# Earlier starts at four stage boundaries of a layernorm, attention and LoRA layer on eight cores

## What was changed

It has four parts. (1) In stage 1 the end of `do_rows`, VectorE's wait for ScalarE and two small row operations, becomes `do_rows_b`, called after the normalization and K projection of the chunk before. (2) V's first input chunk is loaded in four pieces, and TensorE waits for them one by one, as each 8 of the 32 contraction steps begin. (3) The first slice of Q's weights has a buffer of its own from stage 1's end on, and its load is issued on GpSimd's list behind V's weights, once the transfers issued so far on SyncE's list have landed, and no longer at the start of `q_proj`. (4) The final phase's first input half is loaded in four pieces in the same way.

```diff
--- before.py
+++ after.py
@@ -280,7 +280,10 @@
                 a2 = ac.call("activation", rrow[0:1, :], rrow[0:1, :], AF.Exp,
                              scale=-0.5)
                 rowac[0] = a2
-                ve.wait(s_ac, a2)
+
+            def do_rows_b(tc):
+                ri = tc % 2
+                ve.wait(s_ac, rowac[0])
                 ve.wait(s_pe, rowpe[ri])
                 ve.call("tensor_scalar", nrow[ri][0:1, :], srow[ri][0:1, :], -1.0,
                         None, ALU.mult)
@@ -349,6 +352,7 @@
                     if post_hook is not None:
                         xpe[(tc - 1) % 3] = post_hook(tc - 1, xch[(tc - 1) % 3],
                                                       xttl[(tc - 1) % 3])
+                do_rows_b(tc)
                 if tc + 1 < nch:
                     load_chunk(tc + 1)
             do_tts(nch - 1)
@@ -397,8 +401,9 @@
 
             loadx(1)
             pall = [pk[0], pk[1], pk[2], pk[3], pv4[0], pv4[1], pv4[2], pv4[3]]
-            pe.waitd(xv[0])
             for dc in range(32):
+                if dc % 8 == 0:
+                    pe.waitd(xv0[dc // 8])
                 if dc % 4 == 0:
                     pe.waitd(wv_deps[dc // 4])
                 for b in range(8):
@@ -460,11 +465,10 @@
 
 
 
-    def q_proj(xqh0, xqh1, pk, kcs, ksn, kscr, aall, asb, lg):
+    def q_proj(xqh0, xqh1, wq0, gq0, pk, kcs, ksn, kscr, aall, asb, lg):
         with ExitStack() as ps:
             pp = ps.enter_context
-            wq = [pp(nc.sbuf_tensor(f"q_w{i}", [128, 32 * 128], BF16))
-                  for i in range(2)]
+            wq = [wq0, pp(nc.sbuf_tensor("q_w1", [128, 32 * 128], BF16))]
             xqh = [xqh0, xqh1]
             cd = [gd.dma(out=kcs[t][:], in_=i_cos_q[:, t * CH:(t + 1) * CH])
                   for t in range(2)]
@@ -476,9 +480,7 @@
             pdep = [0, 0, 0, 0]
             sdep = None
             rdep = 0
-            gv = [None, None]
-            gv[0] = gd.dma(out=wq[0][:].rearrange("p (a o) -> p a o", a=32),
-                           in_=fview(i_wqT)[:, :, 0:128])
+            gv = [gq0, None]
             for pr in range(NH // 2):
                 pvt = [0, 0]
                 for idx in range(2):
@@ -645,6 +647,8 @@
         ln_pass(i_xTkv, S, sc_xkv, "kv", hook=wk_hook, post_hook=k_hook)
         xqh0 = plk(nc.sbuf_tensor("q_x0", [128, 32 * CH], BF16))
         xqh1 = plk(nc.sbuf_tensor("q_x1", [128, 32 * CH], BF16))
+        wq0 = plk(nc.sbuf_tensor("q_w0", [128, 32 * 128], BF16))
+        gq0 = []
         with ExitStack() as psv:
             xp = [psv.enter_context(nc.sbuf_tensor("kv_x0", [128, 32 * CH], BF16))]
             gdf = gd.frontier()
@@ -656,14 +660,22 @@
                     out=wsb[:].rearrange("p (a o) -> p a o", a=32)[
                         :, piece * 4:(piece + 1) * 4, :],
                     in_=fview(i_wvT)[:, piece * 4:(piece + 1) * 4, :]))
-            xv0 = sy.dma(out=xp[0][:], in_=fview(sc_xkv)[:, :, 0:CH])
+            for d in sy.frontier():
+                gd.wait(*d)
+            gq0.append(gd.dma(out=wq0[:].rearrange("p (a o) -> p a o", a=32),
+                              in_=fview(i_wqT)[:, :, 0:128]))
+            xv0 = [sy.dma(
+                out=xp[0][:].rearrange("p (a t) -> p a t", a=32)[
+                    :, pc * 8:(pc + 1) * 8, :],
+                in_=fview(sc_xkv)[:, pc * 8:(pc + 1) * 8, 0:CH])
+                for pc in range(4)]
             barrier(gd_front=gdf, sy_front=syf)
             kv_sweeps(wsb, kscr, pk, xp, xqh0, xqh1, wv_deps, xv0)
         aall = plk(nc.sbuf_tensor("lp_aall", [128, 32 * NRTOT], BF16))
         asb = plk(nc.sbuf_tensor("lp_as", [128, 32 * RANK], BF16))
         lg = []
         barrier()
-        q_proj(xqh0, xqh1, pk, kcs, ksn, kscr, aall, asb, lg)
+        q_proj(xqh0, xqh1, wq0, gq0, pk, kcs, ksn, kscr, aall, asb, lg)
         barrier()
         lora_pre(xqh0, xqh1, aall, asb, lg)
     syf_q = sy.frontier()
@@ -680,8 +692,10 @@
             pl = pp(nc.psum_tensor("f_pl", [128, CH], F32))
             pls = pp(nc.psum_tensor("f_pls", [RANK, CH], F32))
 
-            xv = [[sy.dma(out=xq[:].rearrange("p (a t) -> p a t", a=32)[:, :, 0:CH],
-                          in_=fview(sc_xkv)[:, :, 3 * CH:4 * CH])],
+            xv = [[sy.dma(out=xq[:].rearrange("p (a t) -> p a t", a=32)[
+                              :, pc * 8:(pc + 1) * 8, 0:CH],
+                          in_=fview(sc_xkv)[:, pc * 8:(pc + 1) * 8, 3 * CH:4 * CH])
+                   for pc in range(4)],
                   [sy.dma(out=xq[:].rearrange("p (a t) -> p a t", a=32)[:, :, CH:2 * CH],
                           in_=fview(sc_xkv)[:, :, 7 * CH:8 * CH])]]
             bias = pp(nc.sbuf_tensor("f_bias", [128, D], F32))
@@ -735,9 +749,12 @@
                     pe.waitd(kv_[ki])
                     pe.waitd(bl_[ki])
                     pe.waitd(bs_[ki])
-                    pe.waitd(xv[tt // 4])
+                    if tt // 4 == 1 or oc > 0:
+                        pe.waitd(xv[tt // 4])
                     pe.wait(s_ve, pdep[par])
                     for dc in range(32):
+                        if oc == 0 and tt // 4 == 0 and dc % 8 == 0:
+                            pe.waitd(xv[0][dc // 8])
                         pe.call("matmul", pb[:],
                                 xq[:, dc * TOWN + (tt // 4) * CH + (tt % 4) * 128:
                                    dc * TOWN + (tt // 4) * CH + (tt % 4 + 1) * 128],
```

## The program it belongs to

```python
xn = _layernorm(x, axis=-1)
...
# attention
qkv = jnp.einsum('bsd,od->bso', xn, w_qkv)
...
q = _apply_rope(q, cos, sin); k = _apply_rope(k, cos, sin)
scores = jnp.einsum('bhqd,bhkd->bhqk', q, k) * scale      # causal
attn = jax.nn.softmax(scores, axis=-1)
out = jnp.einsum('bhqk,bhkd->bhqd', attn, v)
attn_out = jnp.einsum('bso,do->bsd', out, w_o)
...
# dense layer with a shared and a gated LoRA
ffn_out = xn @ kernel + bias + B_eff(A_eff(xn)) + B_shared(A_shared(xn))
...
return x + attn_out + ffn_out
```

## Baseline

| | before |
|---|---|
| time, median of 2 runs | 4550.27 us (4548.7 to 4551.84) |
| profiled execution, time | 4549.61 us |
| its span, slowest core (core 7) | 4548.1 us |
| spans of the 8 cores | 4487.5 to 4548.1 us |
| TensorE busy (matmul) | 3748.9 us, 82% |
| VectorE / ScalarE busy | 1427.8 us / 974.1 us |
| stage 1, first chunk to last K projection | about 0 to 826 us |
| V projection | about 826 to 1327 us |
| Q projection | about 1333 to 1885 us |
| attention | about 1970 to 3415 us |
| final phase | about 3899 to 4548 us |
| mean granted TensorE clock, core 7 | 0.908 of full speed |

### One profiled run, no edit

One profiled execution on the slowest core, in us unless ns is written; L12 is line 12 of the kernel. 1 busy time (PEld: TensorE's weight loads), 2 busy tenths in 40 slices (PEclk: granted clock), 3 DMA queues, 4 the chain that ended last, 5 costly groups with the idle time before them and its releaser, 6 DMA issues.

```text
span 4548.1 us, 46186 instructions; the slowest of 8 cores (4487.5 to 4548.1 us)
## 1 busy us (share of the span) xinstructions
PE 3748.9 (82%) x15376; PEld 1425.1 (31%) x15376; DVE 1427.8 (31%) x2642; ACT 974.1 (21%) x1041; POOL 564.4 (12%) x850
## 2 busy tenths in 40 slices
PE   3788878599977899877878787877788999498989
PEld 0233323244433344322222222222223444233334
DVE  0454446010001222125454545444542010022212
ACT  3111220000000000035556555655561000000000
POOL 1000000000001111022223222232220000000000
PEclk7899999799988999988888888888888999799999
DMA  9754442733339888311111111111116863657673
GB/s 141 126 127 95 88 91 87 154 96 94 93 37 95 83 84 91 40 37 42 42 36 45 42 40 38 41 46 36 42 41 103 130 108 71 154 115 133 132 138 91
DMA packets 448452, 377.94 MB, mean 83 GB/s; under 512 B 193248, under 2 KB 409056, under 8 KB 448096
## 3 DMA queue, kind: packets, MB, share of 16 engines
q0 software_dynamic: 280896, 223.94, 33.4%
q1 hardware_dynamic: 167328, 151.04, 10.9%
HBM read 453.52 MB, written 83.89 MB: 118 GB/s over the span
## 4 chain that ended last, share of the span: by engine, by line
PE 67%; DMA 15%; DVE 9%; issue 3%; ACT 3%; SPq 2%; DVEq 0%; POOL 0%; ACTq 0%; POOLq 0%
PE kp L86 24%; PE w_p L86 9%; PE a_av L86 8%; PE a_rw L81 7%; DMA q_w<-wqT 6%; PE f_p L86 6%; DMA f_at<-sc_at 5%; PE a_s L86 5%; DVE a_rc L81 5%; PE a_s L81 4%; SPq L111 2%; DMA lkv_x<-xTkv 2%; DVE f_s L81 1%; ACT lkv_q L81 1%; PE lp_pl L86 1%
## 5 line engine op out<-in xcount | busy, mean ns | idle before, releaser
L81 ACT ACTIVATE a_p<-a_s,p_btab 128x1024 bf16<-128x1024 f32 x768 | 814.0, 1111 | 1932.9 <-PE a_s L81 1932.9
L86 PE MATMUL f_p<-f_k,f_x 128*128 128x512 bf16 x2048 | 470.5, 389 | 103.9 <-DMA f_x<-sc_xkv 52.0
L86 PE MATMUL kp<-lkv_x,kv_w 128*128 128x512 bf16 x2025 | 460.2, 391 | 94.4 <-DVE lkv_x L81 72.1
L86 PE MATMUL kp<-q_x,q_w 128*128 128x512 bf16 x1984 | 447.6, 384 | 97.7 <-DMA q_w<-wqT 97.5
L81 DVE TENSOR_TENSOR a_w<-a_p 128x512 bf16<-128x512 bf16 x768 | 326.9, 426 | 581.9 <-ACT a_p L81 511.2
L86 PE MATMUL a_av<-a_p,a_v 128*128 128x512 bf16 x1536 | 482.3, 397 | 0.6 <-DVE a_p L81 0.5
L81 DVE CAST kscr<-kp 128x512 bf16<-128x512 f32 x188 | 122.4, 687 | 1077.4 <-PE kp L81 861.0
L86 PE MATMUL w_p<-w_w,p_attn 128*128 128x512 bf16 x1984 | 441.0, 380 | 10.8 <-DMA w_w<-woT 10.8
L81 PE MATMUL a_rw<-a_rc,p_onesf 1*128 1x512 f32 x128 | 120.5, 1038 | 293.3 <-DVE a_rc L81 293.3
L111 POOL DMA_DIRECT2D a_k<-sc_k x384 | 200.5, 524 | 1021.2 <-PE a_s L81 890.9
L86 PE MATMUL a_s<-a_q,a_k 128*128 128x512 bf16 x768 | 314.5, 409 | 13.4 <-DMA a_k<-sc_k 10.1
(11 more groups left out here) (95 smaller groups left out, 2320.2 us busy)
## 6 DMA issues: line engine op xcount, KB each, us to landing
lkv_x<-xTkv POOLq DMA_DIRECT2D x32, 1024.0 KB, 26.7
sc_xkv<-lkv_x SPq DMA_DIRECT2D x128, 256.0 KB, 4.1
q_w<-wqT POOLq DMA_DIRECT2D x32, 1024.0 KB, 14.5
w_w<-woT POOLq DMA_DIRECT2D x8, 4096.0 KB, 32.9
f_k<-kern POOLq DMA_DIRECT2D x8, 4096.0 KB, 39.0
a_k<-sc_k POOLq DMA_DIRECT2D x384, 64.0 KB, 2.2
a_v<-sc_v POOLq DMA_DIRECT2D x192, 128.0 KB, 2.8
kv_x<-sc_xkv SPq DMA_DIRECT2D x4, 4096.0 KB, 18.8
```

The costliest lines, as they stand in the source:

```text
L81: getattr(eng, m)(*aa, **kk).then_inc(s, st)
L86: getattr(eng, m)(*aa, **kk)
```

## Timing with the edit

Change in run time: -0.81%.

The changed kernel is 0.8% faster: the ratio of its time to that of the kernel before is 0.9919, with a 95% interval from 0.9889 to 0.9948, which on 4550.67 us is 37 us. Its profiled execution took 4515.1 us (4549.61 before).

A forecast was written before the change was run, and what follows sets the result against it. The prediction had TensorE standing still at four places for something issued too late: stage 1 -13, V -28, Q -21, final phase 0, in sum -62 us, giving 4488 us (1.4% less), range 4455 to 4522 us.

The forecast's parts named there:

- 13 us forecast: Stage 1: K projection starts 2.2 us earlier for 7 chunks, about -15 us; last chunk gives back some 2 us; net -13 us.
- 28 us forecast: V's start: first quarter lands after 11 to 15 us, later pieces in time; TensorE starts some 30 us earlier; net -28 us.
- a quarter of the transfer (30 us): V's first chunk: a quarter lands after 11 to 15 us, not 44, so TensorE starts some 30 us earlier.
- the 2 us forecast: V's start: the Q slice loaded beside V's first piece may cost 2 us of the some 30 us gained.
- 21 us forecast: Q's start: first slice, 23.9 us on the chain, is already there; second may be a few us late; -21 us.
- 0 forecast: Final phase: input wait shrinks, but third tile still starts at about 3974, awaiting attention rows; 0, at most -10 us.
- The way to a slower kernel: Attention: smaller gaps cost granted clock, 0.85 to 0.80; its 1445 us grow some 80 us, about 4570 us; over 2% slower: 0.03.

## Looking back

### Why the prediction came out as it did

**The outcome.** The change gains 37 us (0.8%), by the stages of the profiled executions: 18.8 us in stage 1, 9.0 us ahead of V with 2.8 us given back inside V, 14.1 us around Q, and nothing in the final phase. The forecast of 62 us less (4488 us) had the direction and the range right, and was too large. The main cause of what was gained is VectorE's order in stage 1: with the wait for ScalarE and two small row operations moved behind the normalization, TensorE's wait fell by 2.3 us per chunk, and the stage became 18.8 us shorter. The main cause of what is missing is V's input: the forecast gave its first piece a quarter of the transfer's time, but the piece landed 27.7 us after its issue on core 1, and TensorE started another 7.0 us after that. Part of the fit of the total is luck: the 5.8 us that stage 1 gave beyond the forecast nearly cancel the 6.9 us that were missing around Q.

**Stage 1: right, and larger than forecast (13 us forecast, 18.8 us measured).** The forecast took the wait alone, 2.2 us for 7 chunks less 2 us in the last. The wait was right in size: TensorE's idle time per chunk fell by 2.3 us (7.71 to 5.41), and the last chunk lost 2.3 us. It was counted once too often: the first of the seven K projections came no earlier (at 127.0 us before and 128.0 us after), behind some 14 us of idle time both times, which on core 0 ended with the load of K's weights. What made the stage gain more than forecast is that the first half of each K projection became shorter by 0.85 us (29.55 to 28.7 us from its first to its last weight load): after the shorter gap TensorE is back at 2.4 GHz sooner. Over the 13 us that begin with a K projection the granted clock was 0.81 before and 0.88 after, with 49 and 54 matmuls. By estimate from these shares, 4.9 and 3.1 us of the 13 are at 1.2 GHz, half speed, and half of the difference, 0.9 us, is time saved. With the few tenths left over, the chunk period went from 92.1 to 88.7 us. With this part of the change alone, six of the eight cores ended stage 1 at 790.7 to 797.0 us, against 796.1 us in the changed kernel. The Trainium skill, "TensorE: Matmul & The Clock Gate", section "What's actually happening", lists two states of the clock gate, a half-rate and a full-rate one. The traces before and after agree: matmuls of 512 columns start every 0.43 us right after a gap, and 31 of them take 6.69 us (0.216 us each) later on.

**V: the step that failed (28 us forecast, 9 us measured).** The forecast divided the transfer's 44 us by four and had TensorE start after 11 to 15 us. The 44 us were a mean over a transfer that shares the engines with V's weights at its beginning and not at its end. With the early Q slice undone, the four pieces landed 25.5, 30.3, 33.9 and 37.2 us after the first issue on core 1, and the last of V's weights 28 us after it; the first quarter took two thirds of the time. (In the changed kernel, where the Q slice also lies beside the later pieces, they landed after 27.7, 39.1, 48.0 and 55.8 us.) Of the 42.7 us gap, two parts were taken apart by runs.

- 6.6 us belong to SyncE's list. The barrier's release stands behind the issue of all four pieces, and the third and fourth issue kept SyncE for 17.5 and 10.9 us (core 1). With the barrier's release put ahead of pieces 2 to 4 the gap was 36.1 us, and TensorE started as piece 1 landed.
- 19.3 us belong to V's weights in flight. When, beyond that, half of the weights waited for piece 1, and the other half had landed before its issue, the piece landed after 5.5 to 8.8 us and the gap was 16.8 us, without a loss in the first chunk. Part of the 19.3 us, by estimate 2.8 us, may be the early Q slice's, which then also came only after piece 1. Against the 51.7 us before that is 34.9 us, about what the forecast wanted from a quarter of the transfer (30 us). The 16.8 us that remain are 9.6 us from the last K projection to the first issue, behind the stage's last stores on SyncE's list, and the piece's own landing.

The early Q slice costs 2.8 us of the gap (39.9 us without it), near the 2 us forecast; over the cores the gaps are 40.8 to 44.8 us with it and 37.6 to 43.3 us without. The Trainium skill, "DMA: Bandwidth & Descriptors", section "Queues, rings and completion order", says that each DMA engine takes turns, packet by packet, among the queues that hold work for it. The landing of 1 MB after 27.7 us beside the weights' queue, and after 5.5 to 8.8 us with no weights in flight, agrees with that.

**Q: right in kind (21 us forecast, 14.1 us in the profiled execution).** The gap ahead of Q fell from 26.8 to 4.4 us, as forecast. The Q projection itself was 8.3 us longer, and the early slice is not the reason: with the early slice alone the projection took 513.2 us, with the barrier's release moved 512.9 us, with half of V's weights held back 510.3 us, and with the final phase's attention rows loaded first 526.7 us; with the slice loaded late it took 517.3 to 522.9 us in three executions. The stage goes with the landing of its slices: from issue to landing the 30 later slices took 480 us in sum before, 498 us after, and 466 us with the early slice alone. What makes this sum change from one execution to the next was not found. From V's end to Q's end, the executions with the slice early gain between 6 and 35 us on those without.

**The final phase: right (0 forecast, 1.9 us longer).** The first tile began 36.6 us earlier, but with both accumulators full the third tile started at 76.9 us after the output projection, and before at 76.2 us. In both it follows the landing of the first attention rows, which VectorE needs, by 0.9 us. The forecast had this wait, and put it down to these rows' place behind 8 MB of input on SyncE's queue. A better place alone does not help: with the rows loaded ahead of the input, the input came so much later that the third tile started at 75.5 us.

**The way to a slower kernel did not come about.** It was that attention's clock falls as the gaps close. LoRA and attention took 1570.4 us, against 1569.3 us before.

### What to carry to other kernels

A load cut into pieces starts its consumer as early as hoped only if, as here, the first piece has the transfer engines to itself for a while and if nothing that the consumer needs, such as a barrier's release, stands behind the other pieces on the issuing engine's list; put the release behind piece 1, and let bulk loads that are needed later wait for it. Never take a piece's landing time as its share of the whole transfer's: read what else is in flight in the first microseconds. And an operation of a narrow chain that does not feed the next wide step belongs behind that step, where an engine has idle time; the gap that it leaves cost clock here as well.

### What the runs showed of the hardware

- Issuing a transfer is not always short for the issuing engine. A 4 MB transfer was issued in 0.4 us when no other bulk transfer was on SyncE's queue, but the third 1 MB piece right behind two others kept SyncE for 17.5 us, and everything behind it on the list waited. With half of V's weights held back, the four issues took 8.9 us together.
- A short gap can cost more than its length: 2.3 us less waiting gave 3.4 us per chunk, 0.85 us of it in the first half of the K projection, where the granted clock rose from 0.81 to 0.88 over 13 us.
- The same 2 MB slice of weights (1 MB as stored on chip) cost V 2.8 us when V's input came in pieces, and 10.9 us when V waited for one 4 MB transfer. The likely reason is that it is the end of that transfer that lies beside the slice: of four pieces, the slice moved the first landing by 2.2 us and the last by 18.6 us.
- 1 MB of V's input landed 25 to 28 us after its issue with four of V's 1 MB weight pieces (as stored, five on one core) in flight, and after 5.5 to 8.8 us with none.
- 1.25 MB put ahead of the final phase's input moved the first matmul back by 23 us, from 9.5 to 32.4 us, although the first 0.25 MB of it had landed after 7 us.
